# Second FFN contraction over 128 rows, with the router's probability moved to the other operand, and load and store transfers issued by two engines

**Trace summary.** One profiled execution on the slowest core, in us unless ns is written; L12 is line 12 of the kernel. 1 busy time (PEld: TensorE's weight loads), 2 busy tenths in 40 slices (PEclk: granted clock), 3 DMA queues, 4 the chain that ended last, 5 costly groups with the idle time before them and its releaser, 6 DMA issues.

```text
span 152.6 us, 4908 instructions; the slowest of 8 cores (150.4 to 152.6 us)
## 1 busy us (share of the span) xinstructions
PE 115.5 (76%) x2108; PEld 71.1 (47%) x2108; DVE 103.4 (68%) x337; ACT 80.0 (52%) x128; POOL 9.0 (6%) x13
## 2 busy tenths in 40 slices
PE   0039677999999996899797786987999987795200
PEld 0024342233264222356564554576879886685100
DVE  0388589970659995878989879989347808650491
ACT  2123869459363679961374999758189005900010
POOL 5000000000194000000000000000000000030000
PEclk9999999999999999999999999999999999999955
DMA  4799999000000000000000000000000000030003
GB/s 96 200 306 189 232 189 333 9 4 0 0 0 4 0 0 2 0 4 2 0 4 0 4 0 0 4 0 9 0 4 6 4 4 4 4 71 6 0 0 71
DMA packets 2853, 6.75 MB, mean 44 GB/s; under 512 B 784, under 2 KB 1424, under 8 KB 2448
## 3 DMA queue, kind: packets, MB, share of 16 engines
q1 hardware_dynamic: 2256, 6.05, 15.8%
q10 hardware_dynamic: 576, 0.40, 1.4%
HBM read 5.92 MB, written 0.52 MB: 42 GB/s over the span
## 4 chain that ended last, share of the span: by engine, by line
PE 57%; DVE 17%; ACT 11%; issue 8%; DMA 3%; SPq 0%; DVEq 0%; ACTq 0%
PE psum L856 8%; PE psum L844 7%; PE psum L1014 6%; PE psum L955 5%; PE psum L998 5%; PE psum L931 4%; ACT pT L411 4%; PE psum L943 3%; DVE early L709 3%; DMA xin<-in_x 3%; PE psum L825 3%; DVE early L715 3%; PE psum L868 2%; ACT x_bd L369 2%; PE psum L964 1%
## 5 line engine op out<-in xcount | busy, mean ns | idle before, releaser
L411 ACT ACTIVATE pT<-psum,shift,exp_scale 128x1024 f32<-128x1024 f32 x16 | 18.6, 1201 | 9.8 <-PE psum L844 9.7
L856 PE MATMUL psum<-pT,early 128*64 128x512 f32 x64 | 16.1, 608 | 0.0
L1014 PE MATMUL psum<-late 64*32 64x32 f32 x512 | 9.1, 193 | 3.4 <-issue 3.4
L955 PE MATMUL psum<-early,tt 64*64 64x64 f32 x256 | 9.2, 221 | 2.0 <-DVE early L715 2.0
L1014 PEld LDWEIGHTS psum<-late 64*32 64x32 f32 x512 | 8.5, 110 | 4.6 <-issue 4.6
L369 ACT ACTIVATE x_bd<-xt 32x256 f32<-32x256 f32 x16 | 10.3, 645 | 0.2
L955 PEld LDWEIGHTS psum<-early,tt 64*64 64x64 f32 x256 | 8.1, 135 | 3.9 <-DVE early L715 2.6
L943 PEld LDWEIGHTS psum<-early,x_bd 64*64 64x64 f32 x256 | 8.0, 135 | 3.5 <-issue 2.7
L818 PE MATMUL psum<-cst,xn 128*128 128x128 f32 x8 | 1.7, 348 | 10.3 <-ACT xn L383 10.3
L943 PE MATMUL psum<-early,x_bd 64*64 64x64 f32 x256 | 8.7, 220 | 1.0 <-DVE early L709 1.0
L931 PE MATMUL psum<-up_tab,hot_up 64*128 64x512 f32 x32 | 8.8, 633 | 0.9 <-issue 0.6
(11 more groups left out here) (155 smaller groups left out, 229.9 us busy)
## 6 DMA issues: line engine op xcount, KB each, us to landing
late<-in_a_down SPq DMA_DIRECT2D x2, 512.0 KB, 11.3
late<-in_b_down SPq DMA_DIRECT2D x2, 512.0 KB, 15.3
wdn<-in_w_down SPq DMA_DIRECT2D x1, 1024.0 KB, 17.5
xin<-in_x SPq DMA_DIRECT2D x4, 128.0 KB, 4.7
up_tab<-in_a_up SPq DMA_DIRECT2D x1, 512.0 KB, 6.5
up_tab<-in_b_up SPq DMA_DIRECT2D x1, 512.0 KB, 9.1
out<-ydn SPq DMA_DIRECT2D x4, 128.0 KB, 2.4
cst<-in_shape_consts SPq DMA_DIRECT2D x1, 272.0 KB, 15.6
```

What stands on the lines that cost most here:

```text
L411: A.activation(pT[:, n % SLOTS, :, :].rearrange("p h q -> p (h q)"), bank_pair(step, r, i), ACT.Exp, bias=shift[:, 0:1], scale=exp_scale[: ...
L856: last = M(bank_at(O_BANK)[half(h), :], vv[:, i, DH * h:DH * h + DH], pT[:, n % SLOTS, h, :], start=i == 0, stop=i == T - 1)
L955: last = M(bank[half(tau), F1 * p:F1 * p + F1], tt[half(tau), g, :], up_a[half(tau), g, :], start=False, stop=p == CHUNK - 1)
L1014: last = M(pair[to:to + G, D1 * g:D1 * g + D1], t2[half(tau), g, k, :], dn_a[half(tau), g, k, :], start=False, stop=k == 1 and g % (G // 2 ...
```

**Starting point.**

| what | before |
|---|---|
| median time, 3 runs | 155.23 us (155.21 to 155.92) |
| the profiled execution's own time | 154.43 us |
| its span, slowest core (all cores) | 152.6 us (150.4 to 152.6) |
| PE busy | 115.5 us (76%) |
| DVE busy | 103.4 us (68%) |
| ACT busy | 80.0 us (52%) |
| POOL busy | 9.0 us (6%) |
| chain that ended last | PE 57%, DVE 17%, ACT 11%, issue 8%, DMA 3% |
| of it, second contraction of the down product (line 1014) | 6% |
| of it, first contraction (line 998) | 5% |

**Computes.**

```python
x = x + ln(attn(ln(x)))              # 2 heads of 64, RMS-normed q and k, n = 1024
x = x + ln(ffn(ln(x)))

def kmoe(x_flat, W_router, A, B, scale, bias, ...):
    vals, idx = jax.lax.top_k(x_flat @ W_router.T, 2)
    probs = jax.nn.softmax(vals, axis=-1)
    xs = x_flat.reshape(-1, d_in1, d_in2)
    Ag, Bg = A[idx], B[idx]
    Y = jnp.einsum('nkoi,nij,nkpj->nkop', Ag, xs, Bg)
    return jnp.einsum('nkop,nk->nop', Y, probs).reshape(-1, d_out1 * d_out2) * scale + bias

def ffn(x):                          # x as rows of 1024
    h = gelu(kmoe(x, W_up, A_up, B_up, ..., 32, 32, 64, 64))
    return kmoe(h, W_down, A_down, B_down, ..., 64, 64, 32, 32)
```

**Change tried.**

- `dstage1` keeps its matmuls, but its result is copied out of PSUM so that the two experts of a row lie in the two halves of the partitions: ACT copies tau = 0 and DVE tau = 1, each in two copies of 64 partitions by 256 elements. Before, DVE multiplied the whole bank by the probability while reading it out.
- `dstage2` contracts both experts of a row in one matmul of 128 rows, where it used two of 64 rows.
- The probability is multiplied into the A rows when DVE reads out `dgather_a`; ACT now reads out every chunk of `dgather_b`. `spread`, which lays out the probabilities, becomes two matmuls without helper constants (the constants go, as does their load).
- One of the two loads of x for round 0 is issued by ACT, the others by SP. The stores of round 1 go out in two parts, the last quarter from ACT.
- `PROGRAM` has a new order throughout: in attention the table work of DVE and the output product of round 0 stand earlier; at the end the norm of round 0 (`end.0.2` to `end.0.4`) stands behind `dstage2` of round 1, and `prob.1.1` and `spread.1.0` stand ahead of the gathers. Three matmuls on zeros (`keep.1.3`) are added behind the last `dstage2`. Of the list, only its end is shown.

```diff
@@ -70,23 +70,23 @@
...
-top2.0.1 gather_a.1.2 stage1.1.0 stage1.1.1 route.0.1 stage1.1.2 dgather_b.0.0 gather_a.1.3 turn_a.1.1 dgather_a.0.0 turn_a.1.2 prob.0.1 dgather_b.0.1
-turn_a.1.3 dgather_a.0.1 dgather_b.0.2 dgather_a.0.2 dgather_b.0.3 stage2.1.0 gelu.1.0 spread.0.0 stage2.1.1 cols.1.0 stage1.1.3 gelu.1.1 stage2.1.2
-stage2.1.3 gelu.1.2 cols.1.1 dstage1.0.0 gelu.1.3 cols.1.2 dstage1.0.1 cols.1.3 dstage1.0.2 dstage1.0.3 dgather_a.0.3 dlogits.1.0 dlogits.1.1
-dlogits.1.2 dlogits.1.3 dstage2.0.0 dstage2.0.1 dstage2.0.2 top2.1.1 dstage2.0.3 route.1.1 dgather_b.1.0 dgather_b.1.1 dgather_a.1.0 dgather_b.1.2
-dgather_b.1.3 end.0.0 end.0.1 prob.1.1 dgather_a.1.1 dgather_a.1.2 end.0.2 dgather_a.1.3 end.0.3 spread.1.0 dstage1.1.0 dstage1.1.1 dstage1.1.2
-dstage1.1.3 dstage2.1.0 dstage2.1.1 end.0.4 dstage2.1.2 dstage2.1.3 end.1.0 end.1.1 end.1.2 end.1.3 end.1.4
...
+gather_a.1.1 gather_a.1.2 top2.0.1 stage1.1.0 stage1.1.1 route.0.1 gather_a.1.3 turn_a.1.1 turn_a.1.2 stage1.1.2 turn_a.1.3 dgather_b.0.0 prob.0.1
+dgather_b.0.1 dgather_b.0.2 dgather_b.0.3 stage2.1.0 gelu.1.0 stage2.1.1 cols.1.0 spread.0.0 gelu.1.1 stage1.1.3 dstage1.0.0 cols.1.1 stage2.1.2
+gelu.1.2 stage2.1.3 gelu.1.3 cols.1.2 cols.1.3 dstage1.0.1 dstage1.0.2 dstage1.0.3 dgather_a.0.0 dlogits.1.0 dgather_a.0.1 dgather_a.0.2 dlogits.1.1
+dgather_a.0.3 dlogits.1.2 dlogits.1.3 dstage2.0.0 dstage2.0.1 dstage2.0.2 top2.1.1 prob.1.1 route.1.1 dstage2.0.3 spread.1.0 dgather_b.1.0
+dgather_a.1.0 end.0.0 end.0.1 dgather_b.1.1 dgather_b.1.2 dgather_a.1.1 dgather_b.1.3 dgather_a.1.2 dgather_a.1.3 dstage1.1.0 dstage1.1.1 dstage1.1.2
+dstage1.1.3 dstage2.1.0 dstage2.1.1 dstage2.1.2 dstage2.1.3 keep.1.3 end.0.2 end.0.3 end.0.4 end.1.0 end.1.1 end.1.2 end.1.3 end.1.4
@@ -96,11 +96,9 @@
 def emptiers(step, r, i):
     if step == "route" and i == 0:
         return "D"
-    if r == 0 and step in ("dgather_b", "dgather_a"):
-        return "AD"[i % 2]
     return {"xnT": "A", "qkv": "A", "kT": "D", "qT": "D", "sel": "D", "back": "D", "wo": "D", "xt": "A", "logits": "D", "dlogits": "D", "route": "AD", "slotp": "D",
-            "gather_b": "D", "gather_a": "A", "stage1": "A", "stage2": "A", "spread": "D", "dgather_b": "A", "dgather_a": "A",
-            "dstage1": "D"}.get(step, "")
+            "gather_b": "D", "gather_a": "A", "stage1": "A", "stage2": "A", "spread": "D", "dgather_b": "A", "dgather_a": "D",
+            "dstage1": "AD"}.get(step, "")
 
 
 def fill_emptied_by(step, r, i):
@@ -221,8 +218,8 @@
 
         h_cols = [a.rearrange("q (o n) -> q o n", o=D1) for a in (late[3][:, :], early[0][:, 0:2 * N])]
         dn_b = late[1][:, :].rearrange("q (g k b) -> q g k b", g=G, k=2)
-        dn_a = late[2][:, :].rearrange("q (g k a) -> q g k a", g=G, k=2)
-        t2 = late[3][:, :].rearrange("q (g k b) -> q g k b", g=G, k=2)
+        dn_a = late[2][:, :].rearrange("q (n a) -> q n a", n=HT)
+        t2 = late[3][:, :].rearrange("q (n b) -> q n b", n=HT)
         stage = [late[i][:, :] for i in (2, 3)]
         ydn = [sb(f"ydn{r}", [P, TH, C]) for r in range(2)]
         gamma_rows = ydn[1][:, 0:2, :]
@@ -235,8 +232,7 @@
         hot_up = [sb(f"hot_up{r}", [P, 2, 2, G]) for r in range(2)]
         hotA, hotB = [[sb(f"hot{ab}{r}", [P, 2, 2, G], BF16) for r in range(2)] for ab in "AB"]
         slot_prob = sb("slot_prob", [P, 2])
-        prob_cols = sb("prob_cols", [HT, 2, G, 2])
-        prob_dn = sb("prob_dn", [P, 2, G, 2])
+        prob_dn = sb("prob_dn", [P, 2, HT])
 
 
         bn = sb("bn", [P, T, 6])
@@ -294,16 +290,14 @@
         def half(tau):
             return slice(HT * tau, HT * tau + HT)
 
-        def evacuate_gather(eng, bank, copy, step, r, i):
-
-            at = slice(CHUNK * i, CHUNK * i + CHUNK)
-            if step == "dgather_b":
-                if r == 1:
-                    eng.wait_ge(S["ring_filled"], CLOSED["dstage1", 0, CHUNKS - 1])
-                return copy(dn_b[:, :, :, at], bank.rearrange("q (b k g) -> q g k b", b=CHUNK, k=2))
+        def place_t2(copy, eng, bank, r, i, tau):
+
             if r == 1:
                 eng.wait_ge(S["dstage2_filled"], CHUNKS)
-            return copy(dn_a[:, :, :, at], bank.rearrange("q (a k g) -> q g k a", a=CHUNK, k=2))
+            n = G * tau + CHUNK * i
+            for k in range(2):
+                last = copy(t2[half(k), n:n + CHUNK, :], bank.rearrange("q (g k b) -> q g k b", g=CHUNK, k=2)[half(tau), :, k, :])
+            return last
 
         def place_x(copy, r, tau, k):
 
@@ -332,12 +326,16 @@
 
             return bank[:, 0:P].rearrange("e (k s g) -> e s k g", k=2, s=2)
 
+        def store(eng, r, t2h, ts):
+            at = TH * C * t2h + C * ts.start
+            eng.dma_start(out[HT * r:HT * r + HT, at:at + C * (ts.stop - ts.start)], ydn[r][half(t2h), ts, :].rearrange("p t c -> p (t c)"))\
+                .then_inc(S["out_stored"], 16)
+
         @block.sync
         def _(sp):
-            for r in range(2):
-                for t2h in range(2):
-                    sp.dma_start(xin[half(t2h), TH * r:TH * r + TH, :].rearrange("p t c -> p (t c)"),
-                                 x[HT * r:HT * r + HT, TH * C * t2h:TH * C * t2h + TH * C]).then_inc(S[f"x_loaded{r}"], 16)
+            for r, t2h in ((0, 0), (1, 0), (1, 1)):
+                sp.dma_start(xin[half(t2h), TH * r:TH * r + TH, :].rearrange("p t c -> p (t c)"),
+                             x[HT * r:HT * r + HT, TH * C * t2h:TH * C * t2h + TH * C]).then_inc(S[f"x_loaded{r}"], 16)
             for dst, src in [(out_w[:, :, :], w_o_bo), (biases[:, 0:F1 + D1], bias_cols), (picks[:, :], pick_consts)]:
                 sp.dma_start(dst, src).then_inc(s_outw, 16)
             for i in range(2):
@@ -349,16 +347,18 @@
                 sp.dma_start(dst, src).then_inc(s_ffnw, 16)
             for step, r, i in PROGRAM:
                 if step == "end" and i == 4:
-                    sp.wait_ge(S[f"out_ready{r}"], 1 if r == 0 else 1 + TH // 2)
-                    for t2h in range(2):
-                        sp.dma_start(out[HT * r:HT * r + HT, TH * C * t2h:TH * C * t2h + TH * C],
-                                     ydn[r][half(t2h), :, :].rearrange("p t c -> p (t c)")).then_inc(S["out_stored"], 16)
-            sp.wait_ge(S["out_stored"], 64)
+                    for part in range(2 if r else 1):
+                        sp.wait_ge(S[f"out_ready{r}"], 1 + part * TH // 2)
+                        ts = slice(TH // 2 * part, TH // 2 * part + TH // 2) if r else slice(0, TH)
+                        for t2h in range(1 if part else 2):
+                            store(sp, r, t2h, ts)
+            sp.wait_ge(S["out_stored"], 6 * 16)
 
         @block.scalar
         def _(act):
             A = nc.scalar
 
+            act.dma_start(xin[half(1), 0:TH, :].rearrange("p t c -> p (t c)"), x[0:HT, TH * C:2 * TH * C]).then_inc(S["x_loaded0"], 16)
             for dst, src, loaded in [(ident, shape_consts[:, 0:P], s_first), (gam[:, :], ln_affine, s_first),
                                      (wqkv[:, :], w_qkv, s_qkvw), (gamma_rows, gammas, s_gammas)]:
                 act.dma_start(dst, src).then_inc(loaded, 16)
@@ -476,8 +476,15 @@
 
                             last = A.activation(x2[:, TH + t, :], x2[:, TH + t, :], ACT.Identity, bias=factor[:, slot, 1, TH + t:TH + t + 1])
                     last.then_inc(S["end_applied"], 1)
-                elif step in ("dgather_b", "dgather_a") and emptiers(step, r, i) == "A":
-                    evacuate_gather(act, filled(step, r, i), copy, step, r, i).then_inc(S["ring_by_A"], 1)
+                    if r == 1:
+                        act.wait_ge(S["out_ready1"], 1 + TH // 2)
+                        store(act, 1, 1, slice(TH // 2, TH))
+                elif step == "dgather_b":
+                    if r == 1:
+                        act.wait_ge(S["ring_filled"], CLOSED["dstage1", 0, CHUNKS - 1])
+                    emptied(copy(dn_b[:, :, :, CHUNK * i:CHUNK * i + CHUNK], filled(step, r, i).rearrange("q (b k g) -> q g k b", b=CHUNK, k=2)))
+                elif step == "dstage1":
+                    emptied(place_t2(copy, act, filled(step, r, i), r, i, 0))
 
         @block.vector
         def _(dve):
@@ -597,10 +604,6 @@
                 chain(V.tensor_scalar(g[:, 2:3], g[:, 1:2], -0.5, 0.5, ALU.mult, ALU.add))
                 chain.then(V.tensor_scalar(g[:, 3:4], g[:, 1:2], 0.5, 0.5, ALU.mult, ALU.add))
                 last = V.tensor_scalar(prob[:, r, la, :], g[:, 2:4], scl[0:HT, la:la + 1], None, ALU.mult)
-                if la == 1:
-                    chain.then(last)
-                    last = V.tensor_tensor(prob_cols[:, r, :, :], g_of.unsqueeze(2).broadcast_to([HT, G, 2]),
-                                           prob[:, r, la, :].unsqueeze(1).broadcast_to([HT, G, 2]), ALU.mult)
                 last.then_inc(S["prob_ready"], 1)
 
             def tiles_by_D(tiles):
@@ -720,16 +723,15 @@
                     dve.wait_ge(S["ring_by_A"], EMPTIED["stage2", r, i]["A"])
```

(67 more changed lines are left out.)

**Forecast.** PE in the FFN down product was taken to bound the kernel. Records -4.3, gaps -1.4, copies +2, placement -2, transfers -1 sum to -6.7 us, so 148.5 us, range 145.5 to 152.

**Outcome.** Change in run time: -3.4%.

The changed kernel took 149.91 us (median of 4 runs, 149.38 to 150.72) beside 155.22 us for the kernel before in the same rounds: a ratio of 0.9656, 95% interval 0.9601 to 0.9711, so 5.3 us or 3.4% faster. In some executions the cores of one die are disturbed; every ratio in this document leaves those out, so a ratio can differ from that of two medians.

A forecast was written before the change was run, and what follows sets the result against it.

The forecast's parts named there:

- Rows are free, so half the matmuls take half the time: FFN down product, second contraction: 128 rows cost about what 64 do; 128 records less per round save 4.3 us in all.
- About half of the issue gaps goes: Last second contraction of the down product: of two issue gaps, 2.8 us together, about half goes with the instructions, 1.4 us.
- The copies behind the first contraction give 2 us back: Behind the first contraction: ACT's two copies take 1.29 us a chunk against PE's 0.97, so 2 us is booked as loss.
- The earlier probability and the moved norm save 2 us ahead of round 1's first contraction: Gathers' stretch: round 0's norm moves behind the last contraction, round 1's probability stands earlier; some 2 us saved.
- Transfers on two queues save one issue at either end: Start and end of the kernel: split loads and stores save one issue of 0.58 us each, about 1 us together.
- The new order in attention is worth nothing, give or take 1 us: Attention: the new order of work was put at zero, give or take 1 us.

The follow-up runs named there:

- Issuing each matmul twice at full clock: Changed kernel with the program list's first 164 words in the old order, plus every second-contraction matmul issued twice: 155.44 us, ratio 0.9958 to the kernel before.
- Putting the transfers back at full clock: Changed kernel with the first 164 list words in old order, plus all x loads from SP and round 1 stores whole at the end: 150.02 us, ratio 0.9597.

**Why the prediction held, and which of its terms were mis-sized.**

The main cause of the faster kernel is the halved number of matmuls in the second contraction of the down product. With that number alone put back (each matmul issued twice) the time was that of the kernel before, ratio 1.0018 (0.9963 to 1.0074). The forecast of 148.5 us lay 1.4 us under the measured 149.9, and its range held the time. By its terms:

- **Rows are free, so half the matmuls take half the time: 4.3 us. Right.** 114 records over 128 rows took 1.96 us, 17.2 ns each, against 16.7 ns over 64 rows, and 256 records fell away.
- **About half of the issue gaps goes: 1.4 us. About right: 0.9 to 1.3 us.** Issue gaps are stretches in which PE waits for nothing that the profile shows. In the second contraction, over both rounds, they fell from 3.4 to 2.1 us on the slowest cores and from 3.1 to 2.2 us in the mean of all eight; the forecast had looked at round 1 alone. Issuing each matmul twice at full clock cost 7.6 us, of which 4.4 are records, but the gaps of that kernel (4.6 us) are more than those of the kernel before, so the 7.6 us are not what the change saved. The gaps recur after about 256 instructions. The Trainium skill (Runtime: NRT & Kernel Launch, section Instruction fetch mechanics) says that instructions are fetched in blocks of 16 KiB, 256 of them. The trace agrees with that: 0.23 MB in 14 packets, 16 KB each. In the traces before and after, all 40 issue gaps of the second contraction end 1.2 to 1.6 us after such a packet has ended. The same section of the Trainium skill calls the cost of a block's end mostly hidden; the gaps here last 0.5 to 1.6 us, where PE takes a block in 2.2 us. So the traces point to the fetch as the cause of the gaps; no run changes the fetch alone.
- **The copies behind the first contraction give 2 us back. Too much: some 0.5 us.** ACT was priced by a strided copy of the same size, 645 ns. The new copy, out of contiguous runs, took 378 ns, so two of them (0.76 us) fit under the 0.99 us that PE needs for a chunk. (The strided copy also reads SBUF and the new one PSUM; no run tells the two differences apart.) What was left was a wait of 0.5 us in round 0 for DVE, which multiplies the A rows only after its placements.
- **The earlier probability and the moved norm save 2 us ahead of round 1's first contraction. Too much: 1.2 us.** Before, it was 5.15 us from the router's end to the first contraction (126.29 to 131.44), with an issue gap of 0.85 us where the probabilities are spread. Now the last chunk of round 0's second contraction runs behind the router, and from its end to the first contraction it is 3.91 us (126.05 to 129.96). What kept the saving small is a new wait: DVE multiplies the first chunk of A rows by the probability (0.69 us), then turns the result of round 0 (1.33 us), and PE waits 0.9 us for that to end before its last gather chunks.
- **Transfers on two queues save one issue at either end, 1 us. Near, but all at one end.** The statistics of x start 1.2 us earlier than in the kernel before (5.7 and 4.4 us in the mean of the cores). Only 0.7 us of it arrives at the first exponential of attention (23.91 and 23.25 us in the mean). The last store brought at most 0.2 us: from the last DVE instruction's start to the end of the span it is 3.5 us before and 3.4 after. Putting the transfers back at full clock cost more, 1.4 us by the mean spans and 2.0 by the ratios, and the statistics then began 1.6 us later.
- **The new order in attention is worth nothing, give or take 1 us. This term was off most, and it hid part of the gain.** With the first 164 words of the program list in their old order the time was 147.8 us, 2.1 less (2.9 by the ratios). In the new order PE has waits around 60 to 64 and 88 to 92 us, after which it ran at 1.2 GHz for some us: on the slowest core a granted clock of 0.58 from 64 to 68 us and 0.50 from 92 to 96. It is the clock: with the new order kept and zeros multiplied in those two waits, all cores stayed at 2.4 GHz there and the time was 148.0 us.

So the main mechanism held, and that the sum came so near is in part luck, as its terms erred both ways: less lost to the copies than booked, less won by the placement, and 2 us lost to a clock that no row of the kernel before had shown to fall in that stretch. The measured terms, -4.4 for the records, -0.9 to -1.3 for the gaps, -1.2 for the placement, -0.7 to -2.0 for the transfers, +0.5 for the copies and +2.1 for the front order, add to between -4.6 and -6.3 us, around the measured -5.3. They come from different cores and runs, and a closer account is open.

**What to carry to other kernels.**

When a run of small matmuls is bound by its number of records, contract over all 128 rows even if another operand has to be rearranged for it; count the issue gaps that recur per 256 instructions as part of the price. After a change, read the granted clock of all cores before reading the stages: here a new order lost 2 us by the clock, most on the two cores where it fell twice, and the slowest core is the time. Price a copy by a row of the same access pattern and the same source memory, not only of the same size.

**What was not expected of the hardware.**

The clock fell in one order of the work and not in another that looks much like it. From 88 to 92 us core 5 was busy for 2.28 of 4 us with the change and fell to the half clock behind it; with the old front order core 5 was busy for 2.41 of the same 4 us and stayed at full clock. What decides between them is not shown here. Matmuls on zeros were enough to hold the clock: with five of them in each wait, no core fell between 56 and 112 us.
